# Sparse causal attention: three kinds of unit, twelve slots, and one GpSimd chain of corrections per step

## What was changed

The four tiles of a group become three kinds of unit: kind 0 holds qt = 0 and qt = 1 side by side (128 and 256 columns), kind 1 is qt = 2, kind 2 is qt = 3, so each unit has one searched tile. A turn is four groups, 12 units and 12 slots, and there are 96 steps in place of 128. GpSimd makes one chain of corrections per step for the four units that are in search (two chains where the four slots wrap around the end of the twelve). The corrected thresholds of a step are read by ACT in the next one, and DVE's exact count reads them two steps later; the scores run 9 units ahead, and `scored`, `stated` and `exped` are signalled in halves of two heads (DVE still waits for both halves of the scores). `probs` has six buffers.

```diff
-    PAIRS = NB * G0
-    UNITS = 2 * TT
-    TURNS = PAIRS // 2
-    SLOTS = UNITS
-    AHEAD = 8
+    KINDS = 3
+    GROUPS = NB * G0
+    IN_TURN = 4
+    UNITS = KINDS * IN_TURN
+    TURNS = GROUPS // IN_TURN
+    SLOTS = UNITS
+    KEPT = 2 * KINDS
+    AHEAD = 9
+    PARTS = ([(0, 0), (1, P)], [(2, 0)], [(3, 0)])
...
         @block.tensor
...
-                pe.wait_ge(exped, after(n))
-                for j in range(R0):
...
+                for h in range(2):
+                    pe.wait_ge(exped, after(n * 2 + h - 1))
+                    for j in (2 * h, 2 * h + 1):
+                        rows = slice(j % 2 * (P // 2), (j % 2 + 1) * (P // 2))
+                        for qt, col in PARTS[u % KINDS]:
+                            L = (qt + 1) * P
+                            nc.tensor.matmul(ps_s[:, j, col:col + L], qT[rows, s, j // 2, qt * P:(qt + 1) * P],
+                                             kT[rows, s, 0:L], start=(col == 0), stop=False, skip_group_check=True)
...
+                    last.then_inc(scored, 1)
...
-                has(scores, 8)
+                has(scores, 9)
...
         @block.vector
...
-                dve.wait_ge(scored, n + 1)
-                last = nc.vector.tensor_reduce(nmax[:, slot, :], ps_s[:, :, 0:(qt + 1) * P], AX.X, ALU.max, negate=True)
-                for j in range(R0 if qt >= 1 else 0):
-
-                    last = nc.vector.bn_stats(stats[:, slot, j, :], ps_s[:, j, 0:qt * P])
-                last.then_inc(stated, 1)
+                dve.wait_ge(scored, 2 * n + 2)
+                for x, (qt, col) in enumerate(PARTS[u % KINDS]):
+                    nc.vector.tensor_reduce(nmax[:, u, x, :], ps_s[:, :, col:col + (qt + 1) * P], AX.X, ALU.max, negate=True)
+                qt, col, _ = searched(u)
+                for j in range(R0):
+
+                    last = nc.vector.bn_stats(stats[:, u, j, :], ps_s[:, j, col:col + qt * P])
+                    if j % 2 == 1:
+                        last.then_inc(stated, 1)
...
-                wait_apart(dve, exped, after(n + 1), passed)
-                dve.wait_ge(moved_near, ii * UNITS + u + 1)
+                wait_apart(dve, exped, after(2 * n + 2), passed)
+                dve.wait_ge(moved, n + 4)
...
                 has(below, 2)
                 has(finish, 1)
                 has(select, 2)
-                has(statistics, 8)
+                has(statistics, 9)
...
         @block.gpsimd
...
-            def move(c, moved):
-
-
-                def stage(ii, u):
-                    units = [v for v in (u, u + 1) if v % TT]
-                    for v in units:
-                        wait_apart(pool, counted[c - (v - u)], searched(ii, v) + 1, pool_passed)
-                    correct(u + c, units, moved)
-                return stage
-
-            def step(has):
-                has(first_guess, 7)
-                has(move(3, moved_near), 3)
-                has(move(1, moved_far), 5)
+            def move_all(at, parity):
+
+
+                units = [(c, at(7 - c)) for c in (3, 2, 1, 0)]
+                units = [(c, unit) for c, unit in units if unit]
+                if not units:
+                    return
+                for c, (ii, v) in units:
+                    wait_apart(pool, counted[c], ii * UNITS + v + 1, pool_passed)
+                before = [v for _, (_, v) in units if v >= units[0][1][1]]
+                wrapped = [v for _, (_, v) in units if v < units[0][1][1]]
+                correct(parity, slice(before[0], before[-1] + 1), None if wrapped else moved)
+                if wrapped:
+                    correct(parity, slice(wrapped[0], wrapped[-1] + 1), moved)
+
+            def step(has, at, u):
+                has(first_guess(u % 2), 8)
+                move_all(at, u % 2)
...
         @block.scalar
...
+                for h in range(2):
+                    act.wait_ge(stated, 2 * n + h + 1)
+                    for j in (2 * h, 2 * h + 1):
+                        for x, (qt, col) in enumerate(PARTS[u % KINDS]):
+                            L = (qt + 1) * P
+                            sums = {"accum_out": rsum[:, i, 0, j:j + 1]} if qt == 0 else {}
+                            last = nc.scalar.activation(exps[u][:, j, col:col + L], ps_s[:, j, col:col + L], ACT.Exp,
+                                                        bias=nmax[:, u, x, j:j + 1], **sums)
+                    last.then_inc(exped, 1)
...
-                    elif c == 3:
-                        act.wait_ge(moved_near, n)
                     else:
-                        act.wait_ge(moved_far, n + c - 1)
+                        act.wait_ge(moved, n + c)
...
-            def step(has):
-                has(exponentials, 7)
+            def step(has, at, u):
+                has(exponentials, 8)
                 has(probs_out(0), 0)
                 has(probs_out(1), 0)
-                has(count_scores(3), 3)
+                has(count_above(3), 4)
                 has(probs_out(2), 0)
-                has(count_scores(2), 4)
+                has(count_above(2), 5)
                 has(probs_out(3), 0)
-                has(count_scores(1), 5)
-                has(count_scores(0), 6)
+                has(count_above(1), 6)
+                has(count_above(0), 7)
                 has(output, 0)
```

More of the change, by code:

```diff
@@ L486, in attend_layer0 @@
 def attend_layer0(nc, a, ident, ident16, v_all, qT_dram, kT_dram, o_all, rsum):
-    PAIRS = NB * G0
-    UNITS = 2 * TT
-    TURNS = PAIRS // 2
-    CHUNKS = TT * (TT + 1) // 2
+    KINDS = 3
[5 more added lines that the diff above has]
+    KEPT = 2 * KINDS
     ROUNDS = KEEP // TOP
-    SEARCHED = 2 * (TT - 1)
-    SLOTS = UNITS
-    AHEAD = 8
+    AHEAD = 9
+    PARTS = ([(0, 0), (1, P)], [(2, 0)], [(3, 0)])
+    CHUNKS = ([(0, 0), (1, 0), (1, 1)], [(2, kb) for kb in range(3)], [(3, kb) for kb in range(4)])
+    PER_GROUP = sum(len(c) for c in CHUNKS)
     with ExitStack() as ctx:
@@ L509, in attend_layer0 @@
         mask = m.sbuf("mask", [P, P], BF16)
-        exps = [m.sbuf(f"exps{u}", [P, R0, (u % TT + 1) * P]) for u in range(UNITS)]
-        probs = [m.sbuf(f"probs{u}", [P, R0, (u % TT + 1) * P]) if u % TT else None for u in range(UNITS)]
+        exps = [m.sbuf(f"exps{u}", [P, R0, sum((qt + 1) * P for qt, _ in PARTS[u % KINDS])]) for u in range(SLOTS)]
+        probs = [m.sbuf(f"probs{u}", [P, R0, (PARTS[u % KINDS][-1][0] + 1) * P]) for u in range(KEPT)]
         junk = m.sbuf("junk", [P, R0, S], U8)
@@ L572, in attend_layer0, with searched, chunk, at @@
         block = ctx.enter_context(nc.Block())
[L574 to L581, removed]
+        def searched(u):
+            qt, col = PARTS[u % KINDS][-1]
+            return qt, col, (qt + 1) * P
+        def chunk(ii, u, x):
+            local = u // KINDS * PER_GROUP + sum(len(CHUNKS[k]) for k in range(u % KINDS)) + x
+            return local % 2, ii * (IN_TURN * PER_GROUP // 2) + local // 2
         def turns(eng, step):
             def run(ii, u, last):
-                def has(stage, ahead):
+                def at(ahead):
                     v = u + ahead
                     if v < 0 or (last and v >= UNITS):
[L591 to L596, removed]
+                        return None
+                    return (ii + 1, v - UNITS) if v >= UNITS else (ii, v)
+                def has(stage, ahead):
+                    unit = at(ahead)
+                    if unit:
+                        stage(*unit)
+                step(has, at, u)
             for u in range(-AHEAD, 0):
@@ L617, in _ @@
             load(1, 1)
-            with sp.Fori(1, TURNS) as ii:
+            with sp.Fori(1, GROUPS // 2) as ii:
                 for s in range(2):
-                    sp.wait_ge(scored, (ii - 1) * UNITS + (s + 1) * TT)
+                    sp.wait_ge(scored, ii * (4 * KINDS) + 2 * KINDS * (s - 1))
                     load(ii * 2 + s, s)
@@ L640, in scores @@
[L640 to L644, removed]
+                g, s, n = u // KINDS, u // KINDS % 2, ii * UNITS + u
+                if u % KINDS == 0:
+                    pe.wait_ge(heads_in[s], 16 * (R0 // 2 + 1) * (ii * (IN_TURN // 2) + g // 2 + 1))
+                for h in range(2):
[7 more added lines that the diff above has]
+                    for j in (2 * h, 2 * h + 1):
+                        for qt, col in PARTS[u % KINDS]:
+                            diagonal = slice(col + qt * P, col + (qt + 1) * P)
+                            last = nc.tensor.matmul(ps_s[:, j, diagonal], ident16[:], mask[:], start=False, stop=True,
+                                                    skip_group_check=True)
+                    last.then_inc(scored, 1)
@@ L646, in stage, with turn @@
+            def turn(x):
                 def stage(ii, u):
-                    if kb > u % TT:
+                    if x >= len(CHUNKS[u % KINDS]):
                         return
[L649 to L655, removed]
+                    qt, kb = CHUNKS[u % KINDS][x]
```

(158 more changed lines are left out.)

39 lines of the change are left out of this document (13 added, 26 removed).

## The computation

```python
draft = jnp.einsum('bhqd,bhkd->bhqk', qr, kr)                    # B=4, H=32, 512 x 512
draft = draft + jnp.where(causal_future, neg, 0.0)
_, draft_indices = jax.lax.top_k(draft, 128)
mask = mask.at[b_idx, h_idx, s_idx, draft_indices].set(0.0)      # neg elsewhere
mask = jnp.where(causal_future[None, None, :, :], neg, mask)
scores = jnp.einsum('bhqd,bhkd->bhqk', qr, kr) / np.sqrt(HD) + mask
attn = jax.nn.softmax(scores, axis=-1)
out = jnp.einsum('bhqk,bhkd->bhqd', attn, v)
```

## The kernel as it stood

| | |
|---|---|
| median of 3 runs | 3982.89 us (3979.93 to 3984.78) |
| the profiled execution's own time | 3985.49 us |
| its span | 3983.7 us |
| busy over the span | PE 3105.8, DVE 2101.4, ACT 1865.0, POOL 1253.4 us |
| count above the threshold, ACT (L923) | 922.7 us in 1536 instructions, and 306.3 us reading its sums |

### Profiler output for the unedited kernel

One profiled execution on the slowest core, in us unless ns is written; L12 is line 12 of the kernel. 1 busy time (PEld: TensorE's weight loads), 2 busy tenths in 40 slices (PEclk: granted clock), 3 DMA queues, 4 the chain that ended last, 5 costly groups with the idle time before them and its releaser, 6 DMA issues. The chain is left out here.

```text
span 3983.7 us, 51329 instructions
## 1 busy us (share of the span) xinstructions
PE 3105.8 (78%) x14329; PEld 2404.6 (60%) x14329; DVE 2101.4 (53%) x5097; ACT 1865.0 (47%) x4928; POOL 1253.4 (31%) x4037
## 2 busy tenths in 40 slices
PE   7646665566666664666689999899999999999977
PEld 5435554455555553555444444488888888888843
DVE  3367777777777776777651111244343443434345
ACT  3488886688888886886020010232322323223211
POOL 1266665566666664664010000010110101101000
PEclk9855555555555555555589999999999999999988
DMA  6500000000000000000210000000000000000000
GB/s 174 164 17 17 17 17 9 17 17 17 17 17 17 17 17 8 17 9 1 87 53 0 0 0 0 32 16 27 11 16 26 11 16 26 11 16 11 0 28 27
DMA packets 84916, 99.01 MB, mean 25 GB/s; under 512 B 4932, under 2 KB 62664, under 8 KB 82144
## 3 DMA queue, kind: packets, MB, share of 16 engines
q1 hardware_dynamic: 84708, 97.11, 7.6%
HBM read 67.73 MB, written 29.36 MB: 24 GB/s over the span
## 5 line engine op out<-in xcount | busy, mean ns | idle before, releaser
L923 ACT ACTIVATE a_junk_act<-a_exps,a_thr 128x256 bf16<-128x256 f32 (+2 forms) x1536 | 922.7, 613 | 35.7 <-POOL a_thr L875 35.6
L674 PEld LDWEIGHTS a_ps_o<-v_all,a_pT 128*128 128x128 f32 x2560 | 575.7, 333 | 16.0 <-issue 13.1
L674 PE MATMUL a_ps_o<-v_all,a_pT 128*128 (+1 forms) x2560 | 570.2, 367 | 10.2 <-ACT a_pT L936 10.2
L1541 POOL TENSOR_TENSOR a_probs<-a_probs,a_rinv 128x1024 f32<-128x1024 f32 x64 | 121.5, 1899 | 1117.7 <-DVE a_rinv L1567 1117.7
L638 PE MATMUL a_ps_s<-a_kT,a_qT 64*128 64x384 f32 (+3 forms) x512 | 118.9, 562 | 443.0 <-ACT a_exps L905 429.3
L638 PEld LDWEIGHTS a_ps_s<-a_kT,a_qT 64*128 64x128 f32 x512 | 64.3, 308 | 493.0 <-ACT a_exps L905 472.2
L905 ACT ACTIVATE a_exps<-a_ps_s,a_nmax 128x384 f32<-128x384 f32 (+3 forms) x512 | 235.8, 527 | 263.8 <-DVE a_stats L709 162.5
L721 DVE TENSOR_SCALAR_CACHE_REDUCE a_junk<-a_exps,a_thr 128x384 uint8<-128x384 f32 (+2 forms) x384 | 212.4, 610 | 243.4 <-POOL a_thr L875 243.4
L1364 PE MATMUL a_ps_p<-a_xT_high,a_w_low 128*128 128x512 f32 (+1 forms) x768 | 316.7, 412 | 6.9 <-DVE a_w_low L1552 6.9
L658 PE MATMUL a_ps_t<-ident_sb,a_probs 128*128 128x128 f32 x1152 | 293.4, 428 | 27.9 <-DVEq L798 27.9
L923 ACT ACTIVATION_READ_ACCUMULATOR a_junk_act<-a_exps,a_thr 128x1 f32 x1536 | 306.3, 199 | 0.0
(11 more groups left out here) (217 smaller groups left out, 6401.7 us busy)
## 6 DMA issues: line engine op xcount, KB each, us to landing
qT_scratch<-p_turned SPq DMA_DIRECT2D x32, 512.0 KB, 3.5
a_qT<-qT_scratch SPq DMA_DIRECT2D x64, 256.0 KB, 2.7
a_loaded<-in_w1T SPq DMA_DIRECT2D x8, 1536.0 KB, 6.3
kT_scratch<-p_turned SPq DMA_DIRECT2D x16, 512.0 KB, 4.7
a_kT<-kT_scratch SPq DMA_DIRECT2D x32, 256.0 KB, 3.5
a_loaded<-in_wo1T SPq DMA_DIRECT2D x8, 1024.0 KB, 4.8
xT_all<-in_qw_gu SPq DMA_DIRECT2D x4, 1376.0 KB, 5.7
p_xT<-in_xT SPq DMA_DIRECT2D x16, 256.0 KB, 2.7
```

What stands on the lines that cost most here:

```text
L674: last = nc.tensor.matmul(ps_o[:, j * HD0:(j + 1) * HD0], pT[:, bank, j * P:(j + 1) * P], v_all[:, i, kb, :], start=(kb == 0 and j == 0), ...
L923: last = nc.scalar.activation(junk_act[:, c, j, 0:L], exps[slot][:, j, 0:L], ACT.Sign, bias=thr[:, slot, j:j + 1], scale=-1.0, accum_out=c ...
```

## Timing with the edit

Change in run time: -5.3%.

The changed kernel takes 3772.06 us (median of 4 runs, 3770.38 to 3774.14) against 3982.43 us (3979.93 to 3984.78) for the kernel before: a ratio of 0.9472 with a 95% interval of 0.9456 to 0.9489, 210 us less.

A forecast was written before the change was run, and what follows sets the result against it. The prediction took a ring of waits as the bound before and ACT, at 40.5 us a group, after. Groups falling from 50 to 45 us save 160 us over 32, less about 10: 3833 us; expected 3835, range 3780 to 3905.

The forecast's parts named there:

- this ring: First attention, per 400 us: DVE waits 62.3 us for GpSimd's thresholds, GpSimd 85.6 for ACT's counts, ACT 31.0 for DVE's statistics.
- the sum: Whole kernel: 5 us x 32 groups = 160 us less, about 10 given back, so 3983 - 150 = 3833 us.
- A group takes 50 us: First attention before the change: 128 exponentials in a steady 400 us are 8 groups, so 50 us each.
- The 45 us after the change: First attention, time per group after the change: ACT's 40.5 us as the limit plus some 4 us for coupling.
- A longer fill and drain give back about 10: Start and end of the first attention: they lengthen, taking about 10 us off the 160 us gain.
- 40.5 us of ACT's work: First attention, per group after the change: ACT becomes the limit at 40.5 us, DVE close behind at 37 us.
- 4 us for coupled engines: First attention, per group: some 4 us added because ACT and DVE are coupled each step.
- the forecast: Whole kernel: 3835 us expected, in 8 cases of 10 between 3780 and 3905; faster 0.89.
- The new wait: ACT's first count of a step waits for corrections started after its last count before; about 4 us of work about covers it.
- the late chain: GpSimd's single chain of corrections per step, starting only when ACT's last count of the step before has ended.
- the prediction's way to the other side: Single late chain uncovered: ACT waits 4 to 5 us in each of 96 steps, some 3995 us; slower given 0.07.

## Looking back

### Why the kernel became faster by more than predicted

**The main cause** is that DVE's exact count no longer waits for GpSimd's chain of the step just before. With that slack put into the kernel before (16 slots, everything but DVE's search one step earlier) it took 3876.3 us in place of 3983.2; with that slack alone taken from the changed kernel it took 3887.8 us in place of 3772.1. The prediction named this ring, by the right waits, and it was right: DVE waited 31.2 us in four groups for a threshold, was late with the statistics, and ACT stood still 23.2 us ahead of its exponentials; in a plain turn after the change neither waits.

**The second cause** was left out. The signals of scores, statistics and exponentials in halves of two heads, which the prediction never spoke of, are worth 40 us in the kernel before, 46 us on top of the slack (3876.3 to 3830.4), and 73 us in the changed kernel (3845.1 without them). They act through PE's queue: in the changed kernel PE's wait for the exponentials ends 1.1 us sooner than without the halves (2.04 in place of 3.11 us idle), and the transposes behind it start as much earlier. ACT waited for these transposes 1.8 us in four groups, and 9.9 us without the halves. The Trainium skill, page PSUM — Partial Sum Buffer, section Engine vs sequencer instructions, says that matmuls start and complete in program order; by that rule a wait of the scores holds up all transposes behind them, and the trace agrees, with 6.63 against 5.48 us from a step's start to its third chunk's transposes.

**The rest**, 58 us from the kernel before with slack and halves (3830.4) to the changed one, belongs to what else was changed, the three kinds and the single chain above all; these weren't tried apart. Some 44 us of it lie in the plain turns (184.5 against 179.0 us), and 14 us in the two turns in which DVE searches a head again: they exceed plain turns by 61 us with slack and halves alone, and by 47 us in the changed kernel. In four groups the kinds and the chain took 13.6 us of waiting for statistics and transposes away (15.4 to 1.8) and 0.9 us of ACT's work, and brought 9.1 us more of waiting for thresholds (3.5 to 12.6). That the gain comes from the even steps, and the single chain is its price, is thus how the waits read, not shown by a run.

**The step that failed** is the sum. It took a group of heads from 50 to 45 us, 160 us over 32 groups, and gave 10 us back for a longer fill and drain: 150 us less, where 210 us were measured. The 60 us that are missing come from three terms, all off to the same side.

- "A group takes 50 us" came from counting exponentials in a stretch of 400 us that was no whole number of turns. From one output to the same one later, four groups took 204.3 us, 51.1 each: 34 us over the kernel.
- The 45 us after the change measured 44.8 (179.0 / 4): 8 us.
- "A longer fill and drain give back about 10": from the first exponentials (180.1 and 183.9 us) to the last output (1908.3 and 1701.7 us), what exceeds eight plain turns is 1728.2 - 8 x 204.30 = 93.8 us before and 1517.8 - 8 x 179.04 = 85.5 us after. So 8 us were gained where 10 were to be lost: 18 us. Of these 93.8 and 85.5 us, 57.9 and 47.1 belong to the rare case, which the prediction left out: in two of the turns DVE searches a head again, and they take 232.8 and 233.7 us before, 206.2 and 199.1 us after. The fill and the drain themselves are left with 35.9 and 38.4 us: they gave back 2 to 3 us, not 10.

In the first of these turns ACT stood still for statistics, before and after:

```profile
713.10 0.58 ACT L905 ACTIVATE a_exps<-a_ps_s,a_nmax 128x384 f32<-128x384 f32 x1 [28.40 <-DVE a_stats L709]
678.66 0.58 ACT L916 ACTIVATE a_exps<-a_ps_s,a_nmax 128x384 f32<-128x384 f32 x1 [26.07 <-DVE a_stats L717]
```

**That the 45 us came out is in part luck.** They were 40.5 us of ACT's work and 4 us for coupled engines, a size for which the prediction gave no working. Measured were 41.2 us of work, 3.2 us of waiting for thresholds, which the prediction held to be about covered, and 0.4 us for transposes. The halves stood at nothing in the sum: without them a group of the changed kernel takes 47.2 us, and the kernel 3845.1, 10 us from the forecast.

**The new wait was sized right in nine of twelve steps.** The prediction held that exponentials and two copies about cover the late chain. In these nine they do, but for about 1 us in one step of three. In the three steps in which the four slots wrap around and two chains run, they don't, which the prediction left out: those steps took 17.6, 16.0 and 16.3 us against 14.4, 6.8 us more in a turn, some 54 us in eight turns. Here is ACT in the first of them, where the first count waits for the second chain's last instruction:

```profile
1102.43 0.61 ACT L930 ACTIVATE a_junk_act<-a_exps,a_thr 128x384 bf16<-128x384 f32 x1 [4.08 <-POOL a_thr L878]
```

With two chains in every step the kernel took 3916.4 us: the prediction's way to the other side (a single late chain that isn't covered, 4 to 5 us late in every step, 3995 us) was the right mechanism, at 144 us for nine more such steps in each turn.

### What to carry to other kernels

When several engines pass work around a ring once in each step, look for the consumer that reads a result of the step just before, and give it one step more by one more slot, before cutting anybody's work; here that was half of the gain (107 of 210 us) at unchanged work. An in-order queue passes a wait on to all that stands behind it, so a finer signal can pay through instructions that it doesn't concern. Measure a period from one event to the same event a whole number of turns later, not by counting in a round stretch of time, and look for turns that are longer than the others before calling the remainder fill and drain.

### What the runs showed of the hardware

GpSimd's small operations cost nearly the same for four times the width: in the changed kernel the product at L874 took 0.22 us for 128x16 and 0.20 us for 128x4, so what counts is the number of chained instructions (10, about 2.8 us from first start to last end). In many places they took up to some three times as long. Here DVE ran the `scalar_tensor_tensor` of L762, which reads two inputs from SBUF, from 1097.70 to 1100.48 us; GpSimd, then DVE:

```profile
1097.45 0.28 POOL L877 TENSOR_SCALAR a_by<-a_by 128x12 f32<-128x12 f32 x1
1097.81 0.71 POOL L878 TENSOR_TENSOR a_thr<-a_thr,a_by 128x12 f32<-128x12 f32 x1
1098.49 0.70 POOL L869 TENSOR_TENSOR a_error<-a_count,a_surplus 128x4 f32<-128x4 f32 x1
1099.27 0.60 POOL L870 TENSOR_TENSOR a_turn_back<-a_error 128x4 f32<-128x4 f32 x1
1099.82 0.72 POOL L871 TENSOR_TENSOR a_square<-a_error 128x4 f32<-128x4 f32 x1
1100.62 0.25 POOL L872 TENSOR_SCALAR a_turn_back<-a_turn_back 128x4 f32<-128x4 f32 x1
```

```profile
1097.70 0.75 DVE L762 SCALAR_TENSOR_TENSOR a_probs<-a_exps,a_bound 128x512 f32<-128x512 f32 x1
```

The Trainium skill, page GPSIMD Engine Reference, section Specifications, says that GpSimd shares its SBUF interfaces with VectorE, with contention when a VectorE instruction has two inputs in SBUF. The trace fits that: 0.60 to 0.72 us during these instructions, 0.20 to 0.25 us just after; the spacing from start to start says the same (0.55 to 0.80 us against 0.16 to 0.31 us in a chain without the overlap). It holds for the whole pipeline: from 300 to 1500 us the chains' `tensor_tensor` instructions took at most 0.29 us where neither of DVE's two lines of this kind (L733, L762) ran (504 instructions), and 0.42 us in the median where one ran all the while (125). The two chains of this wrapped step together took 7.2 us, and 5.1 us in a wrapped step without the overlap (933.81 to 938.92 us). No run took the overlap away, so the cause itself is argued and not shown.
